# The prologue of a macaron layer on eight cores: three squares summed on GpSimd, one product with ones, the past FFN ahead of the own rows' second transposes

## The chip, the cores and the metric

The kernel runs on all 8 cores of one Trainium2 chip (TensorE for products, VectorE, ScalarE and GpSimd for the rest, SyncE for issuing loads). Each core does its own share and the cores do not talk to each other. The time is device microseconds of the slowest core, so lower is better.

## The reference

Input x has 4 sequences of 256 rows of 512 numbers, float32. The layer is

```python
x = x + 0.5 * ffn(layernorm(x))
x = x + attention(layernorm(x))
x = x + 0.5 * ffn(layernorm(x))
```

`ffn(x)` is `((x @ W.T + (x @ A.T) @ B.T) / column_norm) * magnitude`, with rank 32 of A and B, `eff_W = W + B @ A` and `column_norm[o] = sqrt(sum over i of eff_W[o, i]**2)`. `attention` projects to 32 query heads and 8 key and value heads of 128. Each output is half the sum of a sliding-window attention with rope (blocks of 64, the block before and the own) and of a gated linear recurrence (softmax of q and k over the head, gates from k). Then it is rounded to bf16 and multiplied by Wo.

## The kernel before

A core has 128 own rows, the tile `OWN`, and the 128 rows before them in the sequence, the tile `PAST` (zeros for a core with the first half of a sequence). Of the past rows it needs k and v only, so it runs the first FFN on both tiles, too. Everything is float32. A product of 128 rows with a `[128, 512]` operand is two passes of TensorE.

**The prologue**, which is what the change is about, has these steps.

- SyncE issues loads in the order x own, four slices of `fwT` (W transposed), the magnitude, `wkv` and `wq` of unit 0, the rope tables and masks (`cst`), `wkv` and `wq` of unit 1, `wo` of unit 0, `wkv` of unit 2. After that each load waits for its buffer: `wkv` of unit 3 for the first `kv_made`, then `wq` of unit 2, then `wo` of unit 1, and so on. ScalarE's queue issues the LoRA matrices, the identity and x past.
- TensorE runs `WARM_UP` products of ones, the four LoRA products (A with B, zero-padded to 128 rows), and between them the transposes of the normalised own rows (`turn_norm(0, OWN)`). VectorE adds each LoRA product to a slice of `fwT` (`make_eff`), and ScalarE squares the slice into `effsq`.
- VectorE adds the squares in two pairs (`add_squares`), TensorE multiplies each pair with ones (`sum_squares`, accumulated), so that each row holds the column norms squared. ScalarE makes their inverse root as `Ln` and `Exp` (`inv_norm`).
- TensorE does `ffn(0, OWN)`, then transposes (`turn_norm(0, PAST)`) and does `ffn(0, PAST)`. VectorE scales the own result by half the magnitude and `inv_norm` and adds x (`add_ffn_own`). The past one is scaled by `colscale`, their product, which GpSimd makes (`add_ffn_past`).
- The second layernorm is the same again for both tiles: `statistics`, `find_rstd` on ScalarE, `normalise`, `turn_norm(1, ...)`, `copy_norm` to `xT`. Then TensorE begins `project_q(0)` and `project_kv(0)`. It also multiplies x own with the identity into `out_bank`, where the attention's output is accumulated.

**The units**: 8 key and value heads, each with its 4 query heads, in a software pipeline written out by hand. Each engine runs its own list in program order, with semaphores between them. `project_q(u + 2)` runs within unit u in two halves, and needs `wq` of that unit.

**The end**: the last unit's output is added to x in two halves of 256 columns, each normalised, transposed and copied on its own, then the second FFN.

Of the kernel before, what the change touches and what calls it, by code (L numbers as in the profile page):

```python
# [12 lines left out]
P = 128  # L13
B, N, HID = 4, 256, 512
# [25 lines left out]
C_ID, C_COS = 0, P  # L40
# [28 lines left out]
WARM_UP = 13  # L69


def layer_program(nc, xs, wq, wkv, wo, fwT, lora, mag, consts, out):
    ctx = ExitStack()
    with ctx:
# [6 lines left out]
        def sems(name, n=2):  # L81
# [3 lines left out]
        x = sb("x", [P, HALVES, HID])  # L85
# [55 lines left out]
        half_mag = mT[:, :, :].rearrange("p r q -> p (r q)")  # L141
# [6 lines left out]
        ident = cst[:, C_ID:C_COS]  # L148
# [16 lines left out]
        ident_in, tables_in, lora_in, mag_in, fw_in = (  # L165
            sem("ident_in"), sem("tables_in"), sem("lora_in"), sem("mag_in"), sems("fw_in", KT))
        lora_padded, squares_added, eps_set, mag_halved, x_kept, eff_scaled, out_copied = (
            sem(s) for s in ("lora_padded", "squares_added", "eps_set", "mag_halved", "x_kept", "eff_scaled", "out_copied"))
        eff_summed, col_summed, eff_centred = sem("eff_summed"), sem("col_summed"), sem("eff_centred")
        x_summed, out_half_made = sem("x_summed"), sem("out_half_made")  # L170
# [29 lines left out]

        block = ctx.enter_context(nc.Block())

        @block.sync
        def _(sp):
            sp.dma_start(x[:, OWN, :], xs[OWN]).then_inc(x_in[OWN], 16)
            for k in range(KT):
                sp.dma_start(effT[:, k, :], fwT[k * P:(k + 1) * P, :]).then_inc(fw_in[k], 16)
            sp.dma_start(half_mag, mag.to_broadcast([P, HID])).then_inc(mag_in, 16)
# [39 lines left out]
        def _(pe):  # L248
            def turn_norm(r, t):

                pe.wait_ge(xn_made[r], tile_count(r, t))
# [33 lines left out]
            for k in range(KT):  # L285
                if k == KT // 2:
                    pe.wait_ge(ident_in, 16)
# [4 lines left out]
            sum_squares(0)  # L292
            sum_squares(1)
            ffn(0, OWN, (3,))
            turn_norm(0, PAST)
            ffn(0, PAST)

            turn_norm(1, OWN)
            pe.wait_ge(ffn_added, 1)
            pe.matmul(out_bank[:, :], ident, x[:, OWN, :], start=True, stop=False, skip_group_check=True)\  # L300
              .then_inc(x_kept, 1)

            def project_q(u, parts):
                if u == 0:
                    pe.wait_ge(xT_made[1], 1)
# [12 lines left out]
            def project_kv(u, tiles=(OWN, PAST)):  # L318
# [6 lines left out]
                for t in tiles:  # L325
                    if u == 0:
                        pe.wait_ge(xT_made[1], tile_count(1, t))
# [16 lines left out]
            def output(u, heads=range(GRP), part=0):  # L344
# [4 lines left out]
                for h in heads:  # L349
                    pe.matmul(out_bank[:, :], o_r[u % OBUF][:, h, :], wo_hi[u % OBUF][:, h, :],  # L350
                              start=False, stop=False, skip_group_check=True)
# [165 lines left out]
        def _(act):  # L517
            def copy_norm(r, t):
                act.wait_ge(xn_turned[r], tile_count(r, t))
# [3 lines left out]
            def copy_norm_halves():  # L523

                for half in range(2):
# [3 lines left out]
                       .then_inc(xT_made[2], 1)  # L529

# [16 lines left out]
            act.dma_start(cst[:, C_ID:C_COS], consts[:, C_ID:C_COS]).then_inc(ident_in, 16)  # L547
# [540 lines left out]
```

## Time and profile before

| | us |
|---|---|
| median of 3 runs | 154.79 (154.75 to 158.09) |
| the profiled execution | 155.0 |
| its span, slowest core (5) | 153.2 |
| its spans, all cores | 151.9 to 153.2 |
| TensorE busy, slowest core | 146.7 (96% of the span) |
| VectorE, ScalarE, GpSimd busy | 102.3, 98.0, 81.1 |
| DMA | 23.96 MB, 156 GB/s in the mean |

All rows are of core 5. The granted TensorE clock was 1.00 on it. Times count from the first instruction. PE is TensorE, PEld its weight loads, DVE VectorE, ACT ScalarE, POOL GpSimd, SP SyncE; a "q" behind a name is that engine's queue of DMA issues. L264 is line 264 of the kernel.

### The profile page before, as it was taken

The page shows a single profiled execution, that of the slowest core. Times are in us where ns is not written, and L with a number is a line of the kernel's source. Part 1 is how long each engine was busy: PE and PEld are TensorE (multiplying, and loading weights), DVE is VectorE, ACT ScalarE, POOL GpSimd, SP SyncE. Part 2 cuts the span into 40 slices and gives each one's busy share as a digit, 9 for nine tenths or more (in the row PEclk, how much of TensorE's full clock was granted, in tenths as well). Part 3 has the DMA queues.
Part 4 walks back from the last instruction along what each step waited for, and adds up shares of the span by engine and source line. Part 5 has one row for each costly group of instructions (what it writes and reads, how often), then busy time and mean ns, then how long its engine had stood idle before and what let it go on. Part 6 is the DMA issues. An engine that isn't in the chain of part 4 may idle for free.

```text
span 153.2 us, 2597 instructions; the slowest of 8 cores (151.9 to 153.2 us)
## 1 busy us (share of the span) xinstructions
PE 146.7 (96%) x724; PEld 108.3 (71%) x724; DVE 102.3 (67%) x322; ACT 98.0 (64%) x344; POOL 81.1 (53%) x82
## 2 busy tenths in 40 slices
PE   7999898999799999999999999999999999999993
PEld 7753343748568957867886787688778987776971
DVE  2448861557696597869859954993699588256832
ACT  3163422456956997697699669677967797764130
POOL 3004300342764877878578694667666667476100
DMA  4799998078991299079439809602500430000001
GB/s 126 173 304 337 328 344 281 5 175 237 304 332 56 34 351 287 17 257 270 163 94 320 275 2 276 276 0 47 231 0 0 141 137 0 0 0 2 4 0 68
DMA packets 5102, 23.96 MB, mean 156 GB/s; under 512 B 576, under 2 KB 960, under 8 KB 3040
## 3 DMA queue, kind: packets, MB, share of 16 engines
q1 hardware_dynamic: 4752, 23.33, 48.5%
q10 hardware_dynamic: 336, 0.46, 1.1%
q8 instruction: 6, 0.10, 0.3%
q14 instruction: 8, 0.07, 0.2%
HBM read 23.53 MB, written 0.26 MB: 155 GB/s over the span
## 4 chain that ended last, share of the span: by engine, by line
PE 78%; DMA 12%; DVE 4%; SPq 1%; ACT 1%; issue 1%; DVEq 0%
PE bank L329 16%; PE bank L314 15%; DMA wq_raw<-wq_dram 7%; DMA effT<-fwT_dram 6%; PE bank L431 5%; PE bank L470 5%; PE bank L466 5%; PE bank L397 4%; PE bank L350 4%; PE bank L352 4%; PE bank L456 3%; PE bank L264 3%; PE bank L511 2%; PE bank L379 2%; PE bank L404 2%; PE bank L271 1%
## 5 line engine op out<-in xcount | busy, mean ns | idle before, releaser
L989 POOL TENSOR_TENSOR wo_lo<-wo_raw,wo_hi 128x512 fp32r<-128x512 f32 x32 | 40.5, 1276 | 12.0 <-ACT wo_hi L535 11.8
L314 PE MATMUL bank<-wq_raw,xT 128*128 128x512 f32 x64 | 30.4, 597 | 1.0 <-DMA wq_raw<-wq_dram 0.8
L329 PE MATMUL bank<-wkv_raw,xT 128*128 128x256 f32 x128 | 30.1, 379 | 0.0
L329 PEld LDWEIGHTS bank<-wkv_raw,xT 128*128 128x128 f32 x128 | 23.5, 190 | 3.6 <-issue 1.0
L967 POOL TENSOR_TENSOR rc_q<-rc_q,rs_q 128x512 f32<-128x512 f32 x8 | 12.9, 1608 | 14.1 <-DVE rs_q L794 14.1
L535 ACT ACTIVATE wo_hi<-wo_raw 128x512 fp32r<-128x512 f32 x32 | 20.2, 639 | 0.0
L876 DVE CUSTOM_DVE_ANT_0 sc<-bank,cst 128x128 f32<-128x128 f32 x32 | 7.5, 287 | 17.6 <-PE bank L397 17.6
L314 PEld LDWEIGHTS bank<-wq_raw,xT 128*128 128x128 f32 x64 | 10.9, 190 | 9.9 <-issue 9.2
L671 ACT ACTIVATE sc<-sc,scmin 128x128 f32<-128x128 f32 x32 | 12.5, 402 | 1.7 <-DVE scmin L876 1.7
L350 PE MATMUL bank<-wo_hi,o_r 128*128 128x512 f32 x28 | 13.5, 483 | 0.0
L583 ACT ACTIVATE es_q<-bank,nmax_q 128x128 f32<-128x128 f32 x32 | 11.3, 370 | 3.5 <-DVE rs_q L794 3.5
L972 POOL TENSOR_TENSOR rc_k<-rc_k,rs_k 128x256 f32<-128x256 f32 x8 | 5.8, 729 | 10.1 <-DVE rs_k L812 10.1
L352 PE MATMUL bank<-wo_lo,o_r 128*128 128x512 f32 x28 | 11.0, 394 | 0.0
L431 PEld LDWEIGHTS bank<-kg,qg 128*128 128x128 f32 x64 | 8.1, 191 | 2.9 <-DVE kg L897 2.3
L920 DVE SCALAR_TENSOR_TENSOR mix<-sc,srec,bank 128x128 f32<-128x128 f32 x32 | 9.0, 342 | 1.6 <-DVE bank L910 1.6
L983 POOL TENSOR_TENSOR es_k<-es_k,erec_k 128x256 f32<-128x256 f32 x8 | 4.9, 612 | 9.4 <-DVE erec_k L826 9.2
L397 PEld LDWEIGHTS bank<-krT,qrT 128*128 128x128 f32 x64 | 8.3, 191 | 1.0 <-ACT qrT L655 0.2
L431 PE MATMUL bank<-kg,qg 128*128 128x64 f32 (+1 forms) x64 | 8.7, 279 | 0.2 <-DVE kg L897 0.2
L603 ACT ACTIVATE lnk<-bank 128x256 f32<-128x256 f32 x8 | 3.1, 385 | 8.5 <-PE bank L341 8.5
L397 PE MATMUL bank<-krT,qrT 128*128 128x128 f32 x64 | 8.4, 275 | 0.0
L977 POOL TENSOR_TENSOR es_q<-es_q,erec_q 128x512 f32<-128x512 f32 x8 | 8.3, 1039 | 0.0
L466 PE MATMUL bank<-qg,state 128*128 128x256 f32 x32 | 8.2, 379 | 0.0
(126 smaller groups left out, 324.8 us busy)
## 6 DMA issues: line engine op xcount, KB each, us to landing
wq_raw<-wq_dram SPq DMA_DIRECT2D x8, 1024.0 KB, 10.0
wo_raw<-wo_dram SPq DMA_DIRECT2D x8, 1024.0 KB, 6.2
wkv_raw<-wkv_dram SPq DMA_DIRECT2D x8, 512.0 KB, 7.7
effT<-fwT_dram SPq DMA_DIRECT2D x4, 256.0 KB, 7.5
cst<-consts_dram SPq DMA_DIRECT2D x1, 512.0 KB, 13.3
x<-xs_dram SPq DMA_DIRECT2D x1, 256.0 KB, 4.2
x<-xs_dram ACTq DMA_DIRECT2D x1, 256.0 KB, 7.6
mT<-mag_dram SPq DMA_DIRECT2D x1, 256.0 KB, 8.9
```

Of the source, the lines that this page charges most:

```text
L314: mm = pe.matmul(q_bank[:, :], xT[:, k, OWN, :], wq_raw[u % QBUF][:, k, :], start=first, stop=last)
L329: mm = pe.matmul(kv_made_in[:, t, :, :], xT[:, k, t, :], wkv_raw[u % KVBUF][:, k, :], start=k == 0, stop=k == KT - 1)
L350: pe.matmul(out_bank[:, :], o_r[u % OBUF][:, h, :], wo_hi[u % OBUF][:, h, :], start=False, stop=False, skip_group_check=True)
L352: mm = pe.matmul(out_bank[:, :], o_r[u % OBUF][:, h, :], wo_lo[u % OBUF][:, h, :], start=False, stop=u == UNITS - 2 and h == GRP - 1, skip ...
L397: mm = pe.matmul(score_bank[:, r * P:(r + 1) * P], qrT[:, n, 2 * hp:2 * hp + 2, :].rearrange("p h t -> p (h t)"), krT[:, WIN_KEYS[n], :], ...
L431: mm = pe.matmul(lin_bank[:, r * P:r * P + LIN_COLS[n]], qg[:, n, 2 * hp:2 * hp + 2, :].rearrange("p h t -> p (h t)"), kg[:, LIN_KEYS[n]], ...
L466: pe.matmul(parts[n], state[:, n, :], qg[:, n, :, :], start=n == 0, stop=False, skip_group_check=True)
L535: act.activation(wo_hi[g % OBUF][:, h, :], wo_raw[g % 2][:, h, :], ACT.Copy).then_inc(wo_hi_made, 1)
L583: a = act.activation(es_q[u % 2][:, h, :], q_bank[:, h * D:(h + 1) * D], ACT.Exp, bias=nmax_q[u % 2][:, h:h + 1], accum_out=esum_q[u % 2][ ...
L671: a = act.activation(sc[:, r, :], sc[:, r, :], ACT.Exp, scale=-1.0, bias=scmin[:, r:r + 1], accum_out=ssum[:, r:r + 1])
L967: pool.tensor_tensor(rc_q[i][:, :, :], rc_q[i][:, :, :], rs_q[i][:, :, :], ALU.add).then_inc(q_roped, 1)
L989: pool.tensor_tensor(wo_lo[g % OBUF][:, h, :], wo_raw[g % 2][:, h, :], wo_hi[g % OBUF][:, h, :].bitcast(F32), ALU.subtract).then_inc(wo_lo ...
```

## The change

- The loads: the identity travels with x own, as 128 more columns of the same load (`x_ident`). ScalarE's queue loads only the LoRA matrices. x past is issued by SyncE ahead of the last slice of `fwT`. `wq` of unit 0 is issued ahead of `wkv`. 
- Two warm-up products fewer.
- The squares: GpSimd adds the first three in two additions as they come, VectorE adds the fourth, and one product with ones follows instead of two. ScalarE copies the own rows' `xT` behind the first two squares, and makes the past rows' `rstd` ahead of the fourth. VectorE takes the past rows' statistics ahead of the fourth `make_eff`.
- The magnitude is no longer halved: `Ln` takes 4 times the sum, so `inv_norm` holds the half. The own product with the magnitude is split off (`weigh_ffn_own`).
- TensorE transposes the past rows ahead of the product with ones and the fourth own FFN product, and `ffn(0, PAST)` follows at once. The own rows' second pass is normalised, transposed and copied in two halves. `project_q(0)` is whole ahead of `turn_norm(1, PAST)`.
- The product of the identity with x own goes. Instead x own is added when `out_bank` is read in the last unit.

```diff
@@ sync
-            sp.dma_start(x[:, OWN, :], xs[OWN]).then_inc(x_in[OWN], 16)
+            sp.dma_start(x_ident[:, HID:], x_own).then_inc(x_in[OWN], 16)
             for k in range(KT):
+                if k == KT - 1:
+                    sp.dma_start(x[:, PAST, :], x_past).then_inc(x_in[PAST], 16)
                 sp.dma_start(effT[:, k, :], fwT[k * P:(k + 1) * P, :]).then_inc(fw_in[k], 16)
...
+            load_wq(0)
             load_wkv(0)
-            load_wq(0)
-            sp.dma_start(cst[:, C_COS:], consts[:, C_COS:]).then_inc(tables_in, 16)
+            sp.dma_start(cst[:, :], consts).then_inc(tables_in, 16)
@@ tensor (WARM_UP = 13 -> 11)
+            def turn_own_half(half):
+                pe.wait_ge(xn_made[1], half + 1)
+                pe.wait_ge(xT_made[0], 2)
+                for j in range(KT // 2):
+                    k = half * KT // 2 + j
+                    i = pe.transpose(norm_bank[half][:, j * P:(j + 1) * P], xn[OWN][:, k * P:(k + 1) * P], ident)
+                i.then_inc(xn_turned[1], 1)
...
-            def sum_squares(pair):
-                pe.wait_ge(squares_added, pair + 1)
-                mm = pe.matmul(sum_bank[:, :], ones[:, :], effsq[2 * pair], start=pair == 0, stop=pair == 1)
-                if pair == 1:
-                    mm.then_inc(norm_summed, 1)
+            def sum_squares():
+                pe.wait_ge(squares_added, 1)
+                pe.matmul(sum_bank[:, :], ones[:, :], effsq[0], start=True, stop=True).then_inc(norm_summed, 1)
...
             ffn(0, OWN, (0, 1, 2))
-            sum_squares(0)
-            sum_squares(1)
+            turn_norm(0, PAST)
+            sum_squares()
             ffn(0, OWN, (3,))
-            turn_norm(0, PAST)
             ffn(0, PAST)
-
-            turn_norm(1, OWN)
-            pe.wait_ge(ffn_added, 1)
-            pe.matmul(out_bank[:, :], ident, x[:, OWN, :], start=True, stop=False, skip_group_check=True)\
-              .then_inc(x_kept, 1)
+            turn_own_half(0)
+            turn_own_half(1)
...
             project_q(0, range(0, KT // 2))
+            project_q(0, range(KT // 2, KT))
             turn_norm(1, PAST)
-            project_q(0, range(KT // 2, KT))
             project_kv(0)
@@ scalar
             act.dma_start(lora_sb[0:R, :, :], lora).then_inc(lora_in, 16)
-            act.dma_start(cst[:, C_ID:C_COS], consts[:, C_ID:C_COS]).then_inc(ident_in, 16)
-            act.dma_start(x[:, PAST, :], xs[PAST]).then_inc(x_in[PAST], 16)
             act.preload_act_table_set("natural_log_exp_and_others")
             find_rstd(0, OWN)
-            copy_norm(0, OWN)
             for k in range(KT):
+                if k == KT // 2:
+                    copy_norm(0, OWN)
+                if k == KT - 1:
+                    find_rstd(0, PAST)
                 act.wait_ge(eff_made, k + 1)
                 act.activation(effsq[k], effT[:, k, :], ACT.Square).then_inc(squared, 1)
-            find_rstd(0, PAST)
+            copy_norm(0, PAST)
             act.wait_ge(norm_summed, 1)
-            act.activation(inv_norm, sum_bank[:, :], ACT.Ln).then_inc(log_made, 1)
+            act.activation(inv_norm, sum_bank[:, :], ACT.Ln, scale=4.0).then_inc(log_made, 1)
             act.wait_ge(log_made, 1)
             act.activation(inv_norm, inv_norm, ACT.Exp, scale=-0.5).then_inc(inverted, 1)
-            copy_norm(0, PAST)
             find_rstd(1, OWN)
-            copy_norm(1, OWN)
+            copy_own_halves()
@@ vector
-            for k in range(KT):
-                make_eff(k)
-            add_squares(0)
-            add_squares(1)
+            make_eff(0)
+            make_eff(1)
+            make_eff(2)
             statistics(0, PAST)
+            make_eff(3)
             normalise(0, PAST)
+            add_squares()
+            weigh_ffn_own()
             add_ffn_own()
...
-                    dve.tensor_copy(x[:, OWN, :], out_bank[:, :]).then_inc(x_summed, 1)
+                    dve.tensor_tensor(x[:, OWN, :], out_bank[:, :], x[:, OWN, :], ALU.add).then_inc(x_summed, 1)
@@ gpsimd
-            pool.wait_ge(mag_halved, 1)
+            for k in (1, 2):
+                pool.wait_ge(squared, k + 1)
+                if k == 2:
+                    pool.wait_ge(three_added, 1)
+                pool.tensor_tensor(effsq[0], effsq[0], effsq[k], ALU.add).then_inc(three_added, 1)
```

`copy_own_halves` on ScalarE copies the two halves out of `norm_bank[half]` with `xT_made[1]` counted for each, as `copy_norm_halves` does at the end. `normalise(1, OWN)` writes two halves of 256 columns. `project_q(0)` waits for one or both halves.

## Rows read from the trace of the kernel before

**Rows 1.** The page's head, and DMA in 40 equal slices, tenths.

```profile
span 153.2 us, 2597 instructions; the slowest of 8 cores (151.9 to 153.2 us)
...
DMA  4799998078991299079439809602500430000001
```

**Rows 2.** The chain of waits, 0 to 45 us: start us, us, what.

```profile
2.58 8.81 DMA effT<-fwT_dram
...
12.75 2.14 PE bank L271 x4
...
15.75 0.65 PE bank L255 x4
...
17.07 3.71 PE bank L264 x8
...
30.61 10.03 DMA wq_raw<-wq_dram
```

**Rows 3.** Timeline, 8 to 16 us: start us, us, engine, line, operation, tiles, count, idle before.

```profile
8.45 0.60 ACT L521 ACTIVATE xT<-bank 128x512 f32<-128x512 f32 x1 [2.01 <-PE bank L255]
...
9.04 1.43 DVE L750 TENSOR_TENSOR effT<-bank,effT 128x512 f32<-128x512 f32 x2 [1.12 <-DMA effT<-fwT_dram]
...
9.76 0.63 ACT L554 ACTIVATE rc_q<-effT 128x512 f32<-128x512 f32 x1 [0.20 <-DVE effT L750]
9.96 2.74 PE L264 MATMUL bank<-effT,xT 128*128 128x512 f32 x6
...
12.79 0.92 DVE L755 TENSOR_TENSOR rs_q<-rs_q 128x512 f32<-128x512 f32 x1
...
15.00 0.58 ACT L557 ACTIVATE mix<-bank 128x512 f32<-128x512 f32 x1
```

**Rows 4.** Timeline, 19 to 25 us: the second layernorms and the first projection.

```profile
19.49 0.55 DVE L723 TENSOR_SCALAR xn<-x,meanvar,rstd 128x512 f32<-128x512 f32 x1 [0.60 <-ACT rstd L544]
...
20.81 0.70 DVE L743 TENSOR_TENSOR bank<-bank,colscale 128x512 f32<-128x512 f32 x1 [0.78 <-PE bank L264]
...
21.05 1.02 PE L300 MATMUL bank<-x,cst 128*128 128x512 f32 x2
...
21.91 1.97 PE L314 MATMUL bank<-wq_raw,xT 128*128 128x512 f32 x4
...
24.38 0.66 PE L255 MATMUL bank<-cst,xn 128*128 128x128 f32 x4 [0.50 <-DVE xn L723]
...
24.87 1.88 PE L314 MATMUL bank<-wq_raw,xT 128*128 128x512 f32 x4
```

**Rows 5.** Timeline, 26 to 44 us: the first projections and the load in the chain.

```profile
26.59 3.62 PE L329 MATMUL bank<-wkv_raw,xT 128*128 128x256 f32 x16
...
29.88 0.37 ACT L583 ACTIVATE es_q<-bank,nmax_q 128x128 f32<-128x128 f32 x1
...
30.44 1.96 PE L314 MATMUL bank<-wq_raw,xT 128*128 128x512 f32 x4 [0.23 <-issue]
...
40.78 1.96 PE L314 MATMUL bank<-wq_raw,xT 128*128 128x512 f32 x4 [0.79 <-DMA wq_raw<-wq_dram]
```

**Rows 6.** DMA issues: KB each, median us to landing.

```profile
x<-xs_dram ACTq DMA_DIRECT2D x1, 256.0 KB, 7.6
```

**Rows 7.** GpSimd's groups by form: busy us, mean ns of one, idle before.

```profile
L967 POOL TENSOR_TENSOR rc_q<-rc_q,rs_q 128x512 f32<-128x512 f32 x8 | 12.9, 1608 | 14.1 <-DVE rs_q L794 14.1
...
L1001 POOL TENSOR_TENSOR colscale<-mix,mT 128x512 f32<-128x512 f32 x1 | 1.3, 1282 | 2.3 <-ACT mix L559 2.3
```

**Rows 8.** Timeline, 145 to 147 us: the last layernorm in two halves.

```profile
145.10 0.42 DVE L943 TENSOR_TENSOR xn<-bank,x 128x256 f32<-128x256 f32 x1 [0.48 <-PE bank L483]
...
146.58 1.10 PE L511 MATMUL bank<-effT,xT 128*128 128x256 f32 x4 [0.33 <-ACT xT L527]
```

**Rows 9.** TensorE by stretch: us, busy and starts, granted clock, DMA share, GB/s.

```profile
5.10:5.40 0.30, 0.30 (x3) 1.00 0.95 92
5.40:5.70 0.30, 0.30 (x5) 1.00 0.04 12
```

More of the change, by code:

```diff
@@ L37 @@
 PAST, OWN = 0, 1
-C_ID, C_COS = 0, P
+C_COS = 0
 C_SIN = C_COS + HALVES * D
@@ L68, with layer_program @@
 OBUF = LAG + 1
-WARM_UP = 13
-def layer_program(nc, xs, wq, wkv, wo, fwT, lora, mag, consts, out):
+WARM_UP = 11
+def layer_program(nc, x_past, x_own, wq, wkv, wo, fwT, lora, mag, consts, out):
     ctx = ExitStack()
@@ L164, in layer_program @@
         wo_hi_made, wo_lo_made = sem("wo_hi_made"), sem("wo_lo_made")
[L165 to L168, printed above, removed]
+        tables_in, lora_in, mag_in, fw_in = (
+            sem("tables_in"), sem("lora_in"), sem("mag_in"), sems("fw_in", KT))
+        lora_padded, squares_added, eps_set, eff_scaled, out_copied = (
+            sem(s) for s in ("lora_padded", "squares_added", "eps_set", "eff_scaled", "out_copied"))
         eff_summed, col_summed, eff_centred = sem("eff_summed"), sem("col_summed"), sem("eff_centred")
+        three_added = sem("three_added")
         x_summed, out_half_made = sem("x_summed"), sem("out_half_made")
@@ L199, in tile_count, with piece_count @@
             return 1 if t == OWN else 2
+        def piece_count(r, t):
+            if r == 1:
+                return 2 if t == OWN else 3
+            return tile_count(r, t)
         block = ctx.enter_context(nc.Block())
@@ L350, in output @@
                     pe.matmul(out_bank[:, :], o_r[u % OBUF][:, h, :], wo_hi[u % OBUF][:, h, :],
-                              start=False, stop=False, skip_group_check=True)
+                              start=u == 0 and h == 0, stop=False, skip_group_check=True)
                     mm = pe.matmul(out_bank[:, :], o_r[u % OBUF][:, h, :], wo_lo[u % OBUF][:, h, :],
@@ L529, in copy_norm_halves, with copy_own_halves @@
                        .then_inc(xT_made[2], 1)
+            def copy_own_halves():
+                for half in range(2):
+                    act.wait_ge(xn_turned[1], half + 1)
+                    act.activation(xT[:, half * KT // 2:(half + 1) * KT // 2, OWN, :],
+                                   norm_bank[half][:, 0:HID // 2].rearrange("p (k t) -> p k t", k=KT // 2), ACT.Copy)\
+                       .then_inc(xT_made[1], 1)
             def split_wo(g, h):
@@ L722, in normalise, with weigh_ffn_own @@
                     dve.wait_ge(xn_turned[r - 1], tile_count(r - 1, t))
-                dve.tensor_scalar(xn[t][:, :], x[:, t, :], meanvar[:, t, 0:1], rstd[:, t:t + 1],
-                                  ALU.subtract, ALU.mult).then_inc(xn_made[r], 1)
+                pieces = 2 if r == 1 and t == OWN else 1
+                for piece in range(pieces):
+                    cols = slice(piece * HID // pieces, (piece + 1) * HID // pieces)
+                    dve.tensor_scalar(xn[t][:, cols], x[:, t, cols], meanvar[:, t, 0:1], rstd[:, t:t + 1],
+                                      ALU.subtract, ALU.mult).then_inc(xn_made[r], 1)
+            def weigh_ffn_own():
+                y = ffn_bank[OWN][:, :]
+                dve.wait_ge(ffn_made, 1)
+                dve.wait_ge(mag_in, 16)
+                dve.tensor_tensor(y, y, mag_all, ALU.mult).then_inc(ffn_weighed, 1)
             def add_ffn_own():
                 y = ffn_bank[OWN][:, :]
-                dve.wait_ge(ffn_made, 1)
-                dve.wait_ge(mag_halved, 1)
-                dve.tensor_tensor(y, y, half_mag, ALU.mult).then_inc(ffn_weighed, 1)
                 dve.wait_ge(ffn_weighed, 1)
@@ L1077 @@
         past = x[b, half - 1] if half else np.zeros((P, HID), np.float32)
-        arrays = {"xs": np.stack([past, x[b, half]]), **shared, "consts": tables[half]}
+        own = np.concatenate([x[b, half], np.eye(P, dtype=np.float32)], axis=1)
+        arrays = {"x_past": past, "x_own": own, **shared, "consts": tables[half]}
         inputs.append({f"{name}_dram": a for name, a in arrays.items()})
```

35 lines of the change are left out of this document (17 added, 18 removed).

## The prediction

> **What bounds the kernel now.** I read the page's head and its slices first [rows 1], then the chain of waits over the first 45 us [rows 2], then the order in time around each link of it. The head gives a span of 153.2 us on the slowest core, where the same execution took 155.0 us: 1.8 us lie outside the span and stay. The median of the three runs is 154.79, so a saving of s gives 155.0 - s by the profiled run and 154.8 - s by the median; I forecast the median. The slices show the DMA engines loaded from the start, silent in the eighth (26.8 to 30.6 us), then loaded again.
>
> The reader is to see three things in the chain. Up to 24.4 us it alternates between engines: the landing of the last slice of `fwT`, the squares, TensorE's two products with ones, the past rows' FFN, the past rows' second normalisation. From 24.4 to 30.2 it is TensorE alone. Then it goes over a load: `wkv` of unit 3 is issued once the first k and v projection is made, `wq` of unit 2 stands behind it, and lands after 10.03 us [rows 2]. Afterwards TensorE carries it. So what the change must move is the end of the first `project_kv`; what it saves ahead of that point is kept, as nothing later waits for a time that is fixed from the start.
>
> **Part A, up to the own rows' FFN.** Before, the first half of the FFN begins at 9.96, the two products with ones take 12.75 to 14.89, and the own rows' fourth product ends at 15.75, where the past rows' transposes begin [rows 2, 3]. One product with ones goes: 0.86 us of TensorE, as one product of 512 columns is two passes of 0.43 (1.72 for four passes, from 24.87 to 26.59 [rows 4, 5]). Something is put in its place on the same engine: the past rows' first transposes, 0.49 (24.38 to 24.87 [rows 4]). And ScalarE's copy of xT now stands behind two squares. Step by step, with the second slice of `fwT` landing as before: sum with LoRA 9.04 to 9.75 (two sums took 1.43), square 0.63 to 10.4, copy 0.60 to 11.0 (the squares and copies are each about 0.6 long [rows 3]; the waits between engines are 0.03 to 0.05), three products 2.58 to 13.65, transposes to 14.1, product with ones to 15.0, fourth product to 15.85. That is 15.75 again within 0.1: the product saved is spent on the later start and on the transposes. I take 0 for this part.
>
> Its bounds: if the second slice of `fwT` lands 0.7 us earlier (x_past and the identity no longer travel on the other queue beside it; before, x_past took 7.6 us from its issue at 1.6 us [rows 6]), the part gives 0.7. If the squares come last instead, it costs up to 0.3: GpSimd's sum of two 128x512 tiles takes 1.28 [rows 7]; first sum 10.4 to 11.7, second 11.7 to 13.0; VectorE's last sum, 0.7 to 0.92 (0.70 is the length of such an operation alone [rows 4], the one of 0.92 [rows 3] ran beside GpSimd's multiplication), ends at 13.7 to 13.95, under the 14.1 at which TensorE asks for it. With both GpSimd sums at 1.6, the mean of the rope sums [rows 7], it would be 14.35 and the part costs 0.25 to 0.3. The logarithm then begins at 15.05 to 15.3, against 15.00 [rows 3], so the inverse norm holds nothing up.
>
> Free by cover: GpSimd's halving of the magnitude goes (it was off the chain); the factor in the logarithm is part of an instruction that runs anyway. The own rows' load grows by 64 KB of identity, while a load of 64 KB goes from ScalarE's queue. The two warm-up products fewer let the LoRA products begin about 0.4 earlier, but the copy of xT is late next, so nothing comes of it. x_past is issued behind three slices of `fwT` on SyncE's queue, and its statistics stand ahead of the fourth `make_eff` on VectorE: while it has not landed, the fourth slice, its square, the last sum and the product with ones wait behind it. It may land as late as 11.1 before that shows. Statistics and aggregate are about 1.0: the past chain's 3.57 (part C) less two operations of 0.70 and the normalisation's 0.55 leaves 1.6, of which 0.60 is the rstd [rows 4]. With `make_eff` 0.7, square 0.6 and sum 0.7 that is 14.1.
>
> **Part B, the own rows' second pass.** Before: normalise at 19.49, but TensorE is in the past FFN (17.07, 3.71 long [rows 2]) until past 20.6; then transposes, copy, first product of `project_q` at 21.91: 2.42 us [rows 4]. After, the past FFN no longer waits for its transposes at 15.75 and starts at 15.85 instead of 17.07 [rows 2]; 3.44 later, at 19.3, TensorE is free. The same pipeline in halves stands at the kernel's end: first half at 145.10, first product at 146.58, 1.48 us [rows 8]. So `project_q` begins at 19.49 + 1.48 = 20.97: 0.94 earlier. The second half is copied at about 21.3, under the 22.7 at which it is wanted. The product of the identity with x (21.05 [rows 4]) goes; it lay beside ScalarE's copy and is worth nothing by itself. What it did is done by an addition out of the bank in the last unit, in place of a copy; such additions take 0.70 [rows 4], so the difference is between 0 and 0.7, and VectorE has free time there: nothing.
>
> **Part C, the past rows' second pass.** Before, TensorE idled 0.5 at 24.38 for the past rows, with half of `project_q` behind the transposes [rows 4]. Now all four products of `project_q` go first: 20.97 + 3.44 = 24.41. The past chain on VectorE starts once both own halves are normalised, 19.49 + 2 x 0.42 = 20.33, and takes 3.57 from its first multiplication to the transposes (20.81 to 24.38 [rows 4]): 23.9, under 24.41. Transposes 0.49 to 24.9, `project_kv` 3.44 (26.59 to 30.03 [rows 5]) to 28.34. Saved: 1.69, that is 0.94 of part B and 0.75 of idle time.
>
> Behind it, `project_q` of unit 1 waited until 30.44 for the exponentials of q (the last begins at 29.88 [rows 5]), which follow `project_q` of unit 0: that one ends 2.2 earlier now, so this gap of 0.4 goes. On a core where nothing else waits, the saving is then 2.1. On the slowest core TensorE next waits 0.79 for `wq` of unit 2 [rows 5], whose issue follows `project_kv`: 1.7 there. A mix, nearer to the slowest core: **1.8, so 153.0 us.** The DMA engines' silent stretch shrinks from 3.8 us to some 2, and the loads of units 0 and 1 are still in by then.
>
> **The rivals.**
> 1. *The weights land earlier.* The second slice of `fwT` comes 0.7 earlier and part A gives 0.5 to 0.7: 152.3 us. For: ScalarE's x_past shared the engines until about 9.2. Against: the own rows' load is larger. The Trainium skill, DMA: Bandwidth & Descriptors, Queues, rings and completion order, says that each DMA engine takes turns between the queue rows that have work; by that rule this rival would be the forecast. No run here has yet shown the one-queue order.
> 2. *GpSimd and VectorE lock each other out.* The past rows' normalisation would stand at 12.3 beside GpSimd's second sum; if it waits for that sum's end at 13.3 to 13.6, takes 0.55 [rows 4] and only then VectorE adds, TensorE gets its squares at 14.85, 0.75 late: 153.7 us. Against: VectorE's sum beside GpSimd grew from 0.7 to 0.92 only [rows 3, 4], though GpSimd's instruction went on beyond it. The skill's SBUF — State Buffer, Who interferes with whom, says that a VectorE instruction in its two-port mode, or with two SBUF inputs, and a GpSimd one that reads SBUF exclude each other for a whole instruction. By that rule this rival holds; the 0.92 speaks for a partial stall.
> 3. *The clock falls: slower than before.* The granted clock is printed as 1.00 throughout, but the warm-up shows the two levels by its pace: three starts in 0.3 us up to 5.4, five afterwards [rows 9], so 1.2 GHz and then 2.4. In the change TensorE is idle between the end of the LoRA products (about 9.6) and 11.0. The longest idle time beside which the pace of 0.43 was kept is 0.79 [rows 5]. If 1.4 us is too long and the clock takes as long to rise as from 1.0 to 5.4, products run at half pace for 4.4 us and lose 2.2: 155.0 - 1.8 + 2.2, or 155.2 by the median. It decides from the point where the idle time, not the work around it, sets the level.
> 4. *The load takes it back.* If `wq` of unit 2 lands at 40.6 whenever it is issued, because the DMA engines are still on the first loads, only what other cores save counts: 154.6. Against: they are silent for 3.8 us.
> 5. *x_past comes late*, beyond 11.1: each microsecond is one more; at 13.5 the time is 155.4.
>
> **How the numbers follow.** Forecast 0.52; rival 1, 0.20; rival 2, 0.09; rival 3, 0.08; rival 4, 0.05; rival 5, 0.04; none of these, 0.02. Leaving out the ends, 152.0 to 155.1 holds 8 in 10 and more with the bounds of part A (-0.7, +0.3) in it. Faster by over 2% means under 151.7, which asks for more than 3.1 us and so for all of part A and better than the quiet cores' 2.1: 0.06. Slower by over 2% needs two of the rivals together: 0.02. About 2% is what a measurement of this kernel can tell from no change, so "within 2%" gets 0.92.
>
> **What the changed profile would show.** Part A: first FFN product near 11.0, product with ones near 14.1, fourth own product ending near 15.85 (15.2 under rival 1, 16.5 under rival 2). Part B: past FFN done by 19.4, first `project_q` near 21.0. Part C: no TensorE wait before the past transposes near 24.4, `project_kv` done near 28.3. After that: `wkv` of unit 3 issued at 28.5, `wq` of unit 2 landing near 39. The forecast is wrong if the passes of the own FFN last 0.85, if the past transposes wait for VectorE, or if the wait for `wq` grows by what the prologue saves.

## The result and the profile after

| | before | after |
|---|---|---|
| median | 154.77 | 152.56 (152.39 to 152.88, 4 runs) |
| ratio | | 0.986, 95% interval 0.983 to 0.989 |
| the profiled execution | 155.0 | 152.39 |
| its span, slowest core | 153.2 | 150.3 |
| its spans, mean of the cores | 152.46 | 149.90 |

Two of the four executions of the kernel before, and single ones of some kernels below, were in a slower state, with a lower granted clock on some cores, and are left out throughout. Run once more beside the later experiments, the changed kernel gave 0.9868 (0.984 to 0.9895) and a mean span 2.32 us under that of the kernel before, where 2.1 was expected and 1.7 or less if the first result was luck. So it is 1.3 to 1.4% faster, some 2.1 to 2.2 us; 1.8 were forecast. That lies clear of the noise, though within the 2% that was set as the bound.

The page's head, busy rows, slices of DMA and shares of the chain, for the changed kernel:

```profile
span 150.3 us, 2584 instructions; the slowest of 8 cores (149.5 to 150.3 us)
...
PE 145.1 (97%) x716; PEld 107.8 (72%) x716; DVE 101.7 (68%) x322; ACT 98.3 (65%) x345; POOL 81.7 (54%) x83
...
DMA  4999999488970595198079629304300520000002
...
PE 91%; DVE 5%; issue 1%; ACT 1%; POOL 0%; DVEq 0%; POOLq 0%
```

The spans of the eight cores have closed up (149.5 to 150.3, against 151.9 to 153.2 in [rows 1]), but that is this one execution: in others of this kernel the cores lie up to 2.3 us apart. No DMA is left in this core's shares of the chain: neither the landing of `fwT` nor that of `wq`, both in [rows 2]. It is not gone from every core: on core 7 the chain still runs over a load of `fwT`. The silent stretch of the DMA engines (26.8 to 30.6 us in [rows 1]) is gone from this core's slices.

The chain of waits of the changed kernel, core 2, its first 30 us (start us, us, what):

```profile
1.00 5.06 PE bank L295 x22
6.07 2.31 PE bank L306 x4
8.37 0.44 PE bank L265 x4
8.81 1.72 PE bank L306 x4
10.53 2.69 PE bank L283 x6
13.21 0.44 PE bank L265 x4
13.65 1.02 PE bank L290 x2
14.67 0.87 PE bank L283 x2
...
20.65 3.70 PE bank L327 x8
```

L295 is the warm-up, L306 LoRA, L265 transposes, L283 the FFN, L290 the product with ones, L327 `project_q`, L342 `project_kv`. It reads as TensorE from the first warm-up product to the fourth product of the own FFN; only between 15.5 and 20.65 is the own rows' chain last, which is on VectorE and ScalarE but for the transposes. Of the four LoRA products, the first four passes take 2.31 us and the last four 1.72: some of the first ran at the lower clock.

The timeline of the same core, with the instructions that answer to [rows 3 to 5]:

```profile
8.48 0.69 DVE L778 TENSOR_TENSOR effT<-bank,effT 128x512 f32<-128x512 f32 x1 [0.16 <-PE bank L306]
...
9.74 0.58 ACT L534 ACTIVATE xT<-bank 128x512 f32<-128x512 f32 x1
...
10.37 2.84 PE L283 MATMUL bank<-effT,xT 128*128 128x512 f32 x6
...
11.33 1.27 POOL L1031 TENSOR_TENSOR rc_q<-rc_q,rs_q 128x512 f32<-128x512 f32 x1
...
11.88 1.01 DVE L747 TENSOR_SCALAR xn<-x_ident,meanvar,rstd 128x512 f32<-128x512 f32 x1
...
15.57 0.70 DVE L755 TENSOR_TENSOR bank<-bank,mT 128x512 f32<-128x512 f32 x1 [2.08 <-PE bank L283]
...
19.74 0.77 PE L274 MATMUL bank<-x_ident,xn 128*128 128x128 f32 x4 [0.77 <-DVE xn L747]
...
20.65 3.70 PE L327 MATMUL bank<-wq_raw,xT 128*128 128x512 f32 x8
...
22.88 0.55 DVE L747 TENSOR_SCALAR xn<-x_ident,meanvar,rstd 128x512 f32<-128x512 f32 x1 [0.60 <-ACT rstd L565]
...
24.18 0.60 PE L265 MATMUL bank<-x_ident,xn 128*128 128x128 f32 x4
...
24.62 3.62 PE L342 MATMUL bank<-wkv_raw,xT 128*128 128x256 f32 x16
...
28.08 1.92 PE L327 MATMUL bank<-wq_raw,xT 128*128 128x512 f32 x4
```

The past rows' normalisation ends at 23.4 and TensorE takes it up at 24.2, without waiting. `project_q` of unit 1 starts at 28.08 right behind `project_kv`; in [rows 5] there was a gap of 0.4 us.

One core's profile is one draw, so I took the same events from the timelines of all eight cores and averaged them. The stretches between them are:

| stretch, us, mean of 8 cores | before | after | difference |
|---|---|---|---|
| to the first product of the own FFN | 9.93 | 9.91 | 0.0 |
| to VectorE's multiplication by the magnitude (own FFN done) | 5.65 | 5.22 | -0.43 |
| to the first product of `project_q(0)` | 6.01 | 5.08 | -0.93 |
| to the copy of k and v (`project_kv(0)` done) | 8.34 | 7.63 | -0.71 |
| to `project_kv` within unit 0 | 3.92 | 3.49 | -0.43 |
| to the same two units later | 24.23 | 24.16 | -0.07 |
| to the end of the span | 94.38 | 94.41 | +0.03 |

What the prologue saves is kept to the last microsecond of the span.

The 5.65 before is a mixture. On four cores it is 5.35; on the other four, the slowest among them, it is 5.61 to 6.23, as VectorE waits for the last slice of `fwT`.

### The profile page after: what moved, and what is told of

The parts are those of the page before. It is cut to its first block, busy times and chain, and to the rows that moved or that the text cites. A ratio compares the mean times of both kernels' runs of the same rounds, so it can differ in the third digit from the quotient of the medians.

```text
span 150.3 us, 2584 instructions; the slowest of 8 cores (149.5 to 150.3 us)
## 1 busy us (share of the span) xinstructions
PE 145.1 (97%) x716; PEld 107.8 (72%) x716; DVE 101.7 (68%) x322; ACT 98.3 (65%) x345; POOL 81.7 (54%) x83
## 4 chain that ended last, share of the span: by engine, by line
PE 91%; DVE 5%; issue 1%; ACT 1%; POOL 0%; DVEq 0%; POOLq 0%
PE bank L342 18%; PE bank L327 17%; PE bank L444 5%; PE bank L483 5%; PE bank L410 5%; PE bank L479 5%; PE bank L363 4%; PE bank L365 4%; PE bank L295 4%; PE bank L469 3%; PE bank L306 3%; PE bank L524 2%; PE bank L283 2%; PE bank L392 2%; PE bank L417 2%; PE bank L459 1%
## 5 line engine op out<-in xcount | busy, mean ns | idle before, releaser
L1017 POOL TENSOR_TENSOR wo_lo<-wo_raw,wo_hi 128x512 fp32r<-128x512 f32 x32 | 40.4, 1276 | 11.8 <-ACT wo_hi L556 11.6
L327 PE MATMUL bank<-wq_raw,xT 128*128 128x512 f32 x64 | 30.2, 596 | 0.2
L342 PE MATMUL bank<-wkv_raw,xT 128*128 128x256 f32 x128 | 30.1, 379 | 0.0
L342 PEld LDWEIGHTS bank<-wkv_raw,xT 128*128 128x128 f32 x128 | 23.5, 190 | 3.2 <-issue 0.5
L327 PEld LDWEIGHTS bank<-wq_raw,xT 128*128 128x128 f32 x64 | 11.0, 190 | 8.9 <-issue 8.5
```

What stands on the lines that cost most here:

```text
L327: mm = pe.matmul(q_bank[:, :], xT[:, k, OWN, :], wq_raw[u % QBUF][:, k, :], start=first, stop=last)
L342: mm = pe.matmul(kv_made_in[:, t, :, :], xT[:, k, t, :], wkv_raw[u % KVBUF][:, k, :], start=k == 0, stop=k == KT - 1)
L1017: pool.tensor_tensor(wo_lo[g % OBUF][:, h, :], wo_raw[g % 2][:, h, :], wo_hi[g % OBUF][:, h, :].bitcast(F32), ALU.subtract).then_inc(wo_lo ...
```

## The experiments

Each kernel was run with a profile and timed against the kernel before, in three rounds (the first eight) or five (the last four). "Mean span" is the mean over all cores and executions: 32 to 72 spans with a spread of 0.35 to 0.8 us, so it is good to about 0.1, where the time, which is the slowest core's, is good to 0.3. The kernel before had 152.24 to 152.30 in the three sets of rounds. The changed kernel had 150.14 and, in the last set, 149.98; "against the changed kernel" below is against their mean, 150.05, unless said otherwise.

| kernel | ratio (95% interval) | mean span | against the changed kernel |
|---|---|---|---|
| own second pass whole | 0.9867 (0.984 to 0.989) | 150.29 | +0.24 |
| the same, again | 0.988 (0.986 to 0.990) | 150.45 | +0.47 (same rounds) |
| past transposes between the halves | 0.9942 (0.992 to 0.996) | 151.46 | +1.41 |
| two products with ones | 0.9918 (0.989 to 0.995) | 150.81 | +0.76 |
| x_past on ScalarE's queue | 0.9878 (0.985 to 0.991) | 150.38 | +0.33 |
| sums on VectorE | 0.9887 (0.987 to 0.990) | 150.56 | +0.58 (same rounds) |
| 13 warm-up products | 0.9871 (0.982 to 0.993) | 150.27 | +0.22 |
| 7 | 0.9895 (0.985 to 0.994) | 150.02 | 0.0 |
| 3 | 0.9905 (0.987 to 0.994) | 150.69 | +0.64 |
| none | 0.9922 (0.989 to 0.995) | 150.73 | +0.68 |
| before, with `project_q` whole | 0.9926 (0.991 to 0.995) | 151.18 | -1.12 against before |

**The own rows' second pass, whole.**

```diff
-            turn_own_half(0)
-            turn_own_half(1)
+            turn_norm(1, OWN)
...
-            copy_own_halves()
+            copy_norm(1, OWN)
...
-                pieces = 2 if r == 1 and t == OWN else 1
+                pieces = 1
```

> The changed kernel with the own rows' second pass whole again (one normalisation, four transposes, one copy; all else as changed). Theory 'sum of terms on TensorE's chain': the pass from normalise to first projection goes back from 1.4 us to about 2.3, the first project_q starts 0.9 us later and everything behind it too: 0.9 us slower than the changed kernel, ratio to before about 0.992. Rival 'the later idle times swallow it' (project_q whole needs the past rows at a fixed time, the load of wq decides unit 2): under 0.3 us slower.

> The changed kernel with the own rows' second pass whole, again. In its profile the stretch from the weighing to the first project_q is 0.57 us longer on every core, but the mean span over cores and runs was only 0.15 longer. Theory 'the halves are worth their stretch, and the first runs had an early FFN by chance': 0.4 to 0.6 us more in the mean span than the changed kernel of the same rounds. Rival 'something behind gives it back': 0.2 or less.

The first run gave +0.24 and was put down to neither theory, hence the second, which gave +0.47 in the same rounds as the changed kernel. The stretch from the multiplication by the magnitude to `project_q` is 5.64 us in one profile and 5.65 in the other, against 5.08, on every core within 0.02. Of the stretches behind it, the one from unit 0 on is 0.06 shorter on the cores that don't wait for `wq` (24.10 against 24.16; last section), the others are as in the changed kernel. So the halves are worth 0.57 us in their stretch and 0.51 to the end, not the 0.9 that was expected. The mean spans show 0.24 and 0.47, less than that; the rest I put down to when the own FFN happened to start. The second run's slowest core, TensorE:

```profile
20.22 0.66 PE L263 MATMUL bank<-x_ident,xn 128*128 128x128 f32 x4 [0.91 <-DVE xn L744]
21.56 3.70 PE L324 MATMUL bank<-wq_raw,xT 128*128 128x512 f32 x8 [0.69 <-ACT xT L531]
```

From the transposes to the first product are 1.34 us, as against 0.91 in the timeline above; and TensorE waits 0.91 for the normalisation, where before the change it was the one that came late ([rows 4]: normalised at 20.04, TensorE in the past FFN until past 20.6). That wait gone is the other 0.36 of part B. It fits the past FFN's earlier start; no run has that alone.

**The past rows' second transposes between the halves of `project_q`.**

```diff
             project_q(0, range(0, KT // 2))
-            project_q(0, range(KT // 2, KT))
             turn_norm(1, PAST)
+            project_q(0, range(KT // 2, KT))
             project_kv(0)
```

> The changed kernel with the past rows' second transposes between the halves of project_q again. Theory 'sum of terms': TensorE waits for the past rows' normalisation (ready near 23.0) after the first half (done near 22.0), so the first project_kv ends 1.0 us later; and as q is made 1.3 later, the exponentials of q end behind project_kv again, 0.3 to 0.4 more: 1.0 to 1.4 us slower than the changed kernel. Rival 'order within the prologue does not matter, the past chain does': 0 to 0.3 us.

Measured: +1.41. The slowest core's TensorE:

```profile
20.58 1.98 PE L327 MATMUL bank<-wq_raw,xT 128*128 128x512 f32 x4 [0.16 <-ACT xT L548]
23.41 0.66 PE L265 MATMUL bank<-x_ident,xn 128*128 128x128 f32 x4 [0.85 <-DVE xn L747]
...
25.62 3.62 PE L342 MATMUL bank<-wkv_raw,xT 128*128 128x256 f32 x16
29.48 1.96 PE L327 MATMUL bank<-wq_raw,xT 128*128 128x512 f32 x4 [0.24 <-issue]
```

TensorE waits for the past rows again, and the gap ahead of `project_q` of unit 1 is back: 25.62 to 29.48 is 3.86, against 3.46 (24.62 to 28.08). Over the eight cores `project_q` to the copy of k and v takes 8.70 instead of 7.63, and from there to `project_kv` 3.93 instead of 3.49: +1.07 and +0.44. This is the sum of terms and excludes the rival. The 1.41 also has some chance in it: on two cores of this profile VectorE waited 0.80 and 1.14 for x_past, and their own FFN took up to 1.0 longer, though that part of the kernel is unchanged.

**The same edit alone, made to the kernel before.**

```diff
             project_q(0, range(0, KT // 2))
+            project_q(0, range(KT // 2, KT))
             turn_norm(1, PAST)
-            project_q(0, range(KT // 2, KT))
             project_kv(0)
```

> The kernel before with one edit: all of project_q of unit 0 ahead of the past rows' second transposes. Theory 'sum of terms': TensorE's wait of 0.5 to 0.75 for the past rows goes and the first project_kv ends 0.75 us earlier, and the exponentials of q end ahead of it, 0.4 more: the mean span falls by 1.1 to 1.2 us against before. Rival 'the terms only pay together' (the past chain or the load of wq takes over): by 0.5 or less.

Measured: -1.12 in the mean span, ratio 0.9926. The slowest core:

```profile
21.56 3.69 PE L314 MATMUL bank<-wq_raw,xT 128*128 128x512 f32 x8
25.09 0.60 PE L255 MATMUL bank<-cst,xn 128*128 128x128 f32 x4
25.52 3.62 PE L329 MATMUL bank<-wkv_raw,xT 128*128 128x256 f32 x16
28.98 1.92 PE L314 MATMUL bank<-wq_raw,xT 128*128 128x512 f32 x4
```

Two lines exchanged on one engine give half of the whole change's gain: `project_q` to the copy takes 7.62 instead of 8.34, and the gap of 0.43 is gone.

**Two products with ones, sums in pairs on VectorE.**

```diff
-                pe.wait_ge(squares_added, 1)
-                pe.matmul(sum_bank[:, :], ones[:, :], effsq[0], start=True, stop=True).then_inc(norm_summed, 1)
+                for pair in range(2):
+                    pe.wait_ge(squares_added, pair + 1)
+                    mm = pe.matmul(sum_bank[:, :], ones[:, :], effsq[2 * pair], start=pair == 0, stop=pair == 1)
+                mm.then_inc(norm_summed, 1)
```

> The changed kernel with the squares added in two pairs on VectorE and two products with ones; GpSimd adds nothing. Theory 'TensorE's order binds here': one product of 0.86 us more on the chain, 0.6 to 0.9 us slower than the changed kernel. Rival 'the squares bind' (the last sum on VectorE is what TensorE waits for, and GpSimd's sums hold up the past rows' normalisation): VectorE is done no later than now, 0 to 0.4 us.

Measured: +0.76; the own FFN to its multiplication takes 5.90 instead of 5.22, +0.68. The slowest core, TensorE:

```profile
13.41 1.02 PE L291 MATMUL bank<-rc_q,ones 128*128 128x512 f32 x2
14.27 1.02 PE L291 MATMUL bank<-rs_q,ones 128*128 128x512 f32 x2
15.13 4.46 PE L283 MATMUL bank<-effT,xT 128*128 128x512 f32 x10
```

TensorE goes through both without a wait, 0.86 apart. The stretch grows by 0.68 and not by 0.86. The rest fits what GpSimd's sums cost in the changed kernel: there the normalisation takes 1.01 and not 0.55, the first weights of the transposes are loaded 2.58 us behind the start of the own FFN and not 2.25, and behind the transposes TensorE takes 0.50 to the product with ones and 0.96 to the next, where it takes 0.44 and 0.86 here. That is 0.16.

**All three sums on VectorE, one product with ones.**

```diff
-            for k in (1, 2):
-                pool.wait_ge(squared, k + 1)
-                if k == 2:
-                    pool.wait_ge(three_added, 1)
-                pool.tensor_tensor(effsq[0], effsq[0], effsq[k], ALU.add).then_inc(three_added, 1)
...
+                for k in (1, 2):
+                    dve.wait_ge(squared, k + 1)
+                    if k == 2:
+                        dve.wait_ge(three_added, 1)
+                    dve.tensor_tensor(effsq[0], effsq[0], effsq[k], ALU.add).then_inc(three_added, 1)
```

> The changed kernel with all three sums of squares on VectorE, behind the past rows' normalisation; GpSimd adds nothing, and one product with ones stays. Theory 'VectorE has no room there': two sums of 0.7 more, less the 0.45 by which the normalisation is no longer held up beside GpSimd's sum, put the product with ones 0.5 to 0.9 later, and the mean span rises by 0.3 to 0.9 against the changed kernel. Rival 'GpSimd's sums gain nothing': within 0.2.

Measured: +0.58 in the same rounds. The slowest core, VectorE's normalisation and TensorE's product with ones:

```profile
11.74 0.55 DVE L747 TENSOR_SCALAR xn<-x_ident,meanvar,rstd 128x512 f32<-128x512 f32 x1
...
14.46 1.12 PE L290 MATMUL bank<-rc_q,ones 128*128 128x512 f32 x2 [0.89 <-DVE rc_q L789]
```

TensorE waits 0.89 for the last sum. The own FFN to its multiplication is 6.23 instead of 5.22. That is 1.0, of which 0.37 come back in unit 0 (last section). It is even 0.33 more than with two products with ones (5.90). The one product with ones is therefore only worth having because GpSimd can add: with the sums on VectorE its stretch gains nothing.

**x_past on ScalarE's queue.**

```diff
-                if k == KT - 1:
-                    sp.dma_start(x[:, PAST, :], x_past).then_inc(x_in[PAST], 16)
...
             act.dma_start(lora_sb[0:R, :, :], lora).then_inc(lora_in, 16)
+            act.dma_start(x[:, PAST, :], x_past).then_inc(x_in[PAST], 16)
```

> The changed kernel with x_past issued on ScalarE's queue as before, instead of ahead of the last fwT slice. Theory 'earlier weights gave part A its 0.45 us': the second fwT slice lands near 9 again, VectorE waits for it, the own FFN starts up to 0.6 us later and the kernel is 0.3 to 0.6 slower than the changed one. Rival 'TensorE is bound from the first warm-up product on' (no engine waits for the second slice's landing beyond TensorE's own LoRA products): the FFN's start stays within 0.2 us and so does the time.

Measured: +0.33. The own FFN starts at 10.32 instead of 9.91 in the mean. The slowest core of this run (core 7):

```profile
8.80 0.69 DVE L777 TENSOR_TENSOR effT<-bank,effT 128x512 f32<-128x512 f32 x1 [0.36 <-DMA effT<-fwT_dram]
...
10.06 0.58 ACT L532 ACTIVATE xT<-bank 128x512 f32<-128x512 f32 x1
...
10.27 0.69 DVE L777 TENSOR_TENSOR effT<-bank,effT 128x512 f32<-128x512 f32 x1 [0.78 <-DMA effT<-fwT_dram]
...
10.69 1.55 PE L281 MATMUL bank<-effT,xT 128*128 128x512 f32 x3 [0.88 <-ACT xT L532]
```

VectorE waits for `fwT` here, the copy of xT stands behind it, and TensorE idles 0.88 for that copy. In the changed kernel the second sum waits for TensorE's LoRA product alone (0.16, timeline above). The theory of the earlier weights holds for 0.4 us: the second slice lands at 8.41 in the mean, against 7.51 in the changed kernel. It landed at 9.04 before the change, so x_past is not the whole of it. The identity's load also left ScalarE's queue, and no run separates that. Part of the +0.33 can also be one core's wait of 1.30 for `wq` of unit 2, which this profile has (below).

**More and fewer warm-up products.**

```diff
-WARM_UP = 11
+WARM_UP = 13    # and 7, 3, 0
```

> The changed kernel with 13 warm-up products instead of 11. In the changed kernel TensorE has no idle time from 1.0 to 15 us. Theory 'TensorE's own queue sets the FFN's start': two products more, 4 passes of 0.22 at the lower clock or 0.11 at the upper, put the LoRA products, the own FFN and the end 0.2 to 0.9 us later (0.4 in the mean). Rival 'the copy of xT behind two squares sets it': no difference (under 0.2).

> The changed kernel with 7 warm-up products. TensorE-queue theory: the LoRA products start 4 x 2 x 0.22 = 1.7 us earlier, at about 4.2 (their data land near 4.7), run longer at the lower clock, and the own FFN starts 0.3 to 0.8 us earlier than 9.9; 0.3 to 0.8 us faster than the changed kernel. Rival (xT's copy, landing of the second fwT slice near 8): the FFN's start and the time move less than 0.2. Third case: with less to do TensorE stays at 1.2 GHz for longer, and the time grows.

> The changed kernel with 3 warm-up products: TensorE runs out of work near 2.4 us and idles until the LoRA matrices land near 4.7. TensorE-queue theory: no better than 7 products, 0.3 to 0.8 us faster than the changed kernel, unless the idle time puts the rise of the clock off. Clock theory: the rise comes later (after 7 us instead of 5 to 7), LoRA and FFN passes run at half pace, and the time is 1 to 2 us longer than that of the changed kernel.

> The changed kernel without warm-up products. Clock theory: the passes stay at 0.85 us until 8 to 9 us after the start, LoRA products and half of the FFN at half pace, 1.5 to 3 us slower than the changed kernel. TensorE-queue theory with the clock not mattering: equal to 3 products within 0.2.

Thirteen gave +0.22 and a FFN start of 10.22 in the mean (9.91 with eleven): TensorE's own queue matters, as the first theory had it, though at the low end of the expectation. Seven gave nothing in the mean span, where 0.3 to 0.8 were expected, and a worse time: 153.58 in the median. Three and none gave +0.64 and +0.68, less than the clock theory asked for with none (1.5 to 3), but they do not equal seven either. The TensorE timelines of cores 2 and 3 in the run with seven show why:

```profile
1.00 3.35 PE L295 MATMUL bank<-ones 128*128 128x128 f32 x14 [1.00 <-POOL ones L987]
5.01 3.78 PE L306 MATMUL bank<-lora_sb 128*128 128x512 f32 x4 [0.65 <-DMA lora_sb<-lora_dram]
8.58 1.06 PE L265 MATMUL bank<-x_ident,xn 128*128 128x128 f32 x4
9.43 2.48 PE L306 MATMUL bank<-lora_sb 128*128 128x512 f32 x4
```

```profile
4.39 2.15 PE L306 MATMUL bank<-lora_sb 128*128 128x512 f32 x4
6.76 0.63 PE L265 MATMUL bank<-x_ident,xn 128*128 128x128 f32 x4 [0.22 <-DVE xn L747]
...
9.02 2.84 PE L283 MATMUL bank<-effT,xT 128*128 128x512 f32 x6
```

Core 2 ran dry for 0.65 us, waiting for the LoRA matrices, and then did its LoRA passes at 0.85 us, 1.2 GHz, until past 10; core 3 went over almost at once and reached 2.4 GHz within the first four passes. Four cores ran dry, for 0.57 to 0.70, and three of them kept the slower pace for long; the fourth did not. With three products and with none TensorE ran dry on every core, and the own FFN starts at 10.8 and 10.9 in the mean. Their FFNs start at 11.75 and 9.02, and over the eight cores at 8.9 to 11.8, where eleven warm-up products give 9.4 to 10.4. The mean is no worse, but the time is the slowest core's. The mean over runs of the slowest core's span is 151.46 with seven and 150.53 and 150.74 with eleven. No kernel has a shorter time than the changed one.

## Why the prediction held, and where it did not

**The whole.** 153.0 was forecast and 152.6 measured, in the range and on the forecast side. The mechanism was that of the forecast, the sum of terms on TensorE's chain up to the first `project_kv`, kept behind it. Two of its sizes were off, part A's and that of the wait for `wq`, and both made the forecast too small.

**Part A was mis-sized: 0 forecast, 0.45 measured in the two profiles.** The step that failed is "with the second slice of `fwT` landing as before". The first product of the own FFN was put at 11.0 and came at 9.9. The rest of the part, from that product to the end of the own FFN, was put at 4.85 and took 5.2. Of that, 0.16 is that a pass ends 0.59 after its start while the next starts 0.43 after it, and 0.16 the transitions around the transposes (above). With x_past out of the way the second slice is there when TensorE's LoRA product is; putting x_past back on ScalarE's queue moves the FFN's start by 0.4. So rival 1, with a chance of 0.20, was largely what happened in this part.

A second step failed beside it: that of two warm-up products fewer "nothing comes". With 13 the own FFN starts 0.31 later and the mean span is 0.22 longer. And the 0.45 itself has chance in it. The kernel before with `project_q` whole has the same part A as the kernel before, and the two kernels with the pass whole, the changed kernel run again and the one with the past transposes between have that of the changed one. Over these seven profiles the end of the own FFN comes at 15.43 and 15.14 in the mean, 0.3 apart.

The Trainium skill's rule in DMA: Bandwidth & Descriptors, Queues, rings and completion order, that the engines take turns between queue rows, agrees with this run, and the sum by it (152.3) was 0.3 below the measured time, mine 0.4 above it.

**What that part consisted of otherwise.** The accounting of TensorE was right: one product with ones is worth 0.68 (two products run), and the transposes take back half of it. The later start that was to take the other half did not come. On the four cores that did not wait for the last slice of `fwT` before, the stretch was 5.35, so TensorE's order alone gives 0.15; the other 0.28 of the 0.43 is that wait. The prediction counted it in full, since [rows 2] has it on core 5, and gave no weight to the four cores that had none. The copy of xT behind two squares was rightly named as what the own FFN would wait for: its product follows the start of the copy by 0.63 or 0.64 on every core, as against 1.5 before, when the copy was early. But TensorE's LoRA products end within 0.05 of the copy's end (10.32 and 10.36 on core 2), so by the trace moving one of them alone would gain little on this core; no run tests it.

**Part B was right, 0.94 against 0.93.** 0.57 is the halves, 0.36 that TensorE is free when the own rows come; the prediction had both and did not divide them. From the normalisation to the first product are 1.38 us (19.27 to 20.65), where the kernel's end has 1.48. The addition that does the work of the removed identity product costs nothing: the stretch that it lies in is 0.03 longer.

**Part C was right:** 0.75 forecast, 0.71 measured, and 0.43 for the exponentials of q where 0.4 were forecast. The edit alone gives 1.12 on the kernel before.

**The slowest core's wait for `wq` was wrongly read.** I took the 0.79 of [rows 5] for a thing of the slowest core that goes on to hold back its saving. In the profile of before, four of eight cores waited, 0.46 to 0.79; in that of the changed kernel none, in its second profile one (0.16), in others up to three cores, at most 1.30. The load is issued behind `project_kv`, as it was, at 28.2 instead of 30.3 in the mean, and lands at 36.0 instead of 39.2, at about the time at which TensorE asks for it, early on some cores and late on others. It took 8.8 us in the profile of before, 8.1 in that with `project_q` whole and 7.8 in that of the changed kernel. In all profiles but that of before, 15 of 104 cores waited. With a single profile of before it is not shown that its four were chance alone, but a fixed cost of the slowest core it is not, and so the forecast should have used 2.1 to 2.2 and not a mix with 1.7. With that and part A's 0.45 the sum would have been 2.5, which is what the two profiles show between their means (152.46 and 149.90). Over all runs it is 2.1 to 2.3 (152.3 to 150.05): the profile of before was drawn 0.2 above its mean, that of the changed kernel 0.15 below.

**Rival 2, the locking of GpSimd and VectorE, happens, and costs little.** The normalisation takes 1.01 beside GpSimd's second sum and 0.55 without it. The sum ends at 12.60, the normalisation at 12.89. One core alone reads like an instruction that is slowed, but the ten profiles with GpSimd's sums (80 cores) show a wait. Wherever the normalisation begins over 0.3 before the sum's end it ends 0.28 or 0.29 behind it, on all cores, and it takes from 0.64 to 1.60 accordingly. So it does its work of 0.55 once the sum is all but done (0.27 before its recorded end; spans on GpSimd are rough). The Trainium skill, SBUF — State Buffer, Who interferes with whom, says that one excludes the other for a whole instruction, and these traces agree. What the rival had wrong is the time: the sum was put at 13.3 to 13.6 and ends at 12.60, as the squares come early. So TensorE loses some 0.16 and not 0.75.

**Rival 3, the clock, did not occur with eleven warm-up products.** The idle time of 1.4 us that it starts from did not come about: the own FFN started at 9.9 and not at 11.0, and TensorE idled on two cores only, for 0.47 and 0.55. With seven it did on some cores, and made no run slower than the kernel before. Rival 4 is excluded by the landing of `wq` at 33.3 to 37.5, not at 40.6.

**Rival 5, a late x_past, occurs in a small size.** It lands before 10 on all cores, and yet VectorE waits for it on one core of the changed kernel, core 7:

```profile
9.71 0.69 DVE L735 BATCH_NORM_STATS2 stat<-x_ident 128x6 f32<-128x512 f32 x1 [0.80 <-DMA x_ident<-x_past_dram]
```

There the own FFN takes 5.30 instead of 5.20. The prediction's bound, 11.1, went with an own FFN that starts at 11.0. With one that starts at 9.3, as on a core of the kernel with the past transposes between, a landing near 10.5 made it 6.21. So moving x_past behind three slices of `fwT` gains 0.4 in the start and gives some of it back on single cores.

## What to carry to other kernels

Work out for each engine's list what stands ahead of the instruction that will be late next, and exchange the two where the data of the one are there already: two lines in TensorE's list gave half of this change. When a wait on one core goes into a bound, work the bound out again if the work behind it may start earlier. Before a wait in one profile enters a sum, look whether the other cores have it too, and make small comparisons on means over cores and runs or on stretches between two events, where 0.1 us shows. And when the time is that of the slowest of eight cores, an edit that leaves the mean as it is but widens the spread loses.

## What the hardware showed that I had not expected

- The moment at which TensorE's clock rises differs between cores and runs of one kernel. With eleven warm-up products the four first LoRA passes took 2.31 us on core 2, where four at 2.4 GHz take 1.72, and the own FFN started between 9.4 and 10.4 on the eight cores. The Trainium skill, TensorE: Matmul & The Clock Gate, Part 1, says that the same kernel crosses at different points from run to run; the traces agree. In this kernel it is the larger part of the spread between cores, as all stretches behind the own FFN agree to some 0.1 us between cores that don't wait for `wq`.
- In unit 0, VectorE's first masked operation starts 1.63 us after TensorE's first score product in the changed kernel, and 1.21 in the kernel with all sums on VectorE, though the operations and their order are the same there. It gives that kernel 0.37 us back. The kernel with the own pass whole has 1.21, too, but there the second masked operation starts 0.56 behind the first, not 0.21, and 0.06 come back; the kernel before does the same. So a delay of 0.34 to 0.42 stands ahead of the first of these operations or of the second, or is not seen here, and it is the same on all cores of a kernel. No engine is shown as late; what differs is how many instructions stand ahead in VectorE's list. The cause is open, and no run was made for it.

The rows to the last point, the changed kernel (core 2), the kernel with the sums on VectorE (core 5) and the second run with the own pass whole (core 7):

```profile
35.88 1.05 PE L410 MATMUL bank<-krT,qrT 128*128 128x128 f32 x8
...
37.51 0.29 DVE L907 CUSTOM_DVE_ANT_0 sc<-bank,cst 128x128 f32<-128x128 f32 x1 [1.98 <-PE bank L410]
```

```profile
36.80 1.05 PE L410 MATMUL bank<-krT,qrT 128*128 128x128 f32 x8
...
38.01 0.29 DVE L912 CUSTOM_DVE_ANT_0 sc<-bank,cst 128x128 f32<-128x128 f32 x1 [1.56 <-PE bank L410]
```

```profile
36.79 1.05 PE L407 MATMUL bank<-krT,qrT 128*128 128x128 f32 x8
...
38.00 0.29 DVE L904 CUSTOM_DVE_ANT_0 sc<-bank,cst 128x128 f32<-128x128 f32 x1 [1.56 <-PE bank L407]
38.56 0.29 DVE L904 CUSTOM_DVE_ANT_0 sc<-bank,cst 128x128 f32<-128x128 f32 x1
```
